# The norm stage of a fused attention and convolution kernel: group norm in halves on GpSimd, layer norm on ScalarE, stores and bias through SyncE

## The edit

GpSimd does the multiplication and the addition of the group norm, each in two halves of 4 x 128 elements. VectorE keeps the moments, takes the reciprocal of a standard deviation that ScalarE computes with a square root, forms the shift, copies one half of the transposes out of PSUM, and copies the pair bias out. ScalarE normalises all eight pieces and copies the other half out. The pair bias is made by two matmuls a step with 512 columns, with the bias weights (padded to 32 columns) as the stationary operand; it goes to a new DRAM tensor `pair_bias` and is read back at the end of the stage in the layout that the attention wants. All stores of the stage are issued by SyncE. In the diff, removed lines are left out; the old functions stand in the listing above.

```diff
+            sp.dma_start(b["wb"][:, 0:HEADS], d["wb"]).then_inc(w_in, 16)
+            pool.memset(b["wb"][:, :], 0.0).then_inc(wb_zeroed, 1)
...
+    HALF = T * P // 2
...
+        bq = [sb(f"no_bq{s}", [P, HALF]) for s in range(2)]
...
+        zp = [ctx.enter_context(nc.psum_tensor(f"no_zp{k}", [P, HALF], F32)) for k in range(4)]
+        bp = [ctx.enter_context(nc.psum_tensor(f"no_bp{k}", [P, HALF], F32)) for k in range(2)]
...
+        def run(eng, step, last):
+            turns = (NQ - 8) // RING
+            for i in range(RING):
+                step(i, i, 0)
+            with eng.Fori(0, turns) as m:
+                for u in range(RING, 2 * RING):
+                    step(m * RING + u, u, m)
+            for i in range(RING + turns * RING, last):
+                step(i, i, 0)
+        def uses(n, u, t, ring):
+            return u // ring if isinstance(n, int) else t * (RING // ring) + u // ring
+        def before(n, end):
+            return not isinstance(n, int) or n < end
         @block.sync
         def _(sp):
...
+            def load(n, u):
+                s = u % RING
                 for r in range(RQ):
                     for t in range(WT):
...
+                        of = xv[t][:, :, n * RQ + r, :] if isinstance(n, int) else xv[t][:, :, ds(n * RQ + r, 1), :].squeeze(2)
+                        sp.dma_start(xt[s][:, r * WT + t, :], of).then_inc(loaded[s], 16)
+            def store(n, u):
+                hold(sp, z0_ready, n + 1, sp_passed)
+                hold(sp, z1_ready, n + 1, sp_passed)
+                sp.dma_start(d["znt"][:, ds(n * (T * P), T * P)], zt[u % 2][:, :]).then_inc(stored[u % 2], 16)
+            def bias_store(p, k):
+                hold(sp, b_read, p + 1, sp_passed)
+                for g in range(4):
+                    sp.dma_start(d["bias"][:, ds(p * (4 * HALF) + g * HALF, HALF)], bq[k][32 * g:32 * g + HEADS, :])\
+                        .then_inc(bias_out[k], 16)
+            def step(n, u, t):
+                if before(n, NQ - RING):
+                    hold(sp, scaled, n * 2 + 2, sp_passed)
+                    load(n + RING, u + RING)
+                if u >= 1 and before(n, NQ + 1):
+                    store(n - 1, u - 1)
+                if u >= 4 and u % 2 == 0:
+                    bias_store(u // 2 - 2 if isinstance(n, int) else t * (RING // 2) + (u // 2 - 2), u // 2 % 2)
+            for n in range(RING):
+                load(n, n)
+            run(sp, step, NQ + 3)
+            for k in range(2):
+                sp.wait_ge(stored[k], NQ // 2 * 16)
+                sp.wait_ge(bias_out[k], NQ // 4 * 64)
+            rows = d["bias"].rearrange("h (b t m n) -> t h m b n", t=WT, m=BW // WT, n=N)
+            for j in range(WT):
+                for h in range(HEADS):
+                    sp.dma_start(b["nbias"][:, j, h, :], rows[j, h]).then_inc(bias_in, 16)
         @block.gpsimd
         def _(pool):
...
+            def scale(n, u, t):
+                s = u % RING
+                pool.wait_ge(loaded[s], (uses(n, u, t, RING) + 1) * (T * 16))
+                if u >= RING:
+                    pool.wait_ge(z_psum, n * 2 - 2 * (RING - 1))
+                parts = [slice(k * T // 2, (k + 1) * T // 2) for k in range(2)]
+                for of in parts:
+                    pool.tensor_tensor(xn[s][:, of, :], xt[s][:, of, :], bcast_rows(b["gn_a"][:, :], T // 2), ALU.mult)\
+                        .then_inc(scaled, 1)
+                for k, of in enumerate(parts):
+                    pool.wait_ge(scaled, n * 2 + (k + 1))
+                    pool.tensor_tensor(xn[s][:, of, :], xn[s][:, of, :], bcast_rows(b["gn_b"][:, :], T // 2), ALU.add)\
+                        .then_inc(lifted, 1)
+            pool.memset(eps[:, :], LN_EPS).then_inc(eps_ready, 1)
+            run(pool, scale, NQ)
         @block.vector
         def _(dve):
...
+            def moments(n, u):
+                s, k = u % RING, u % 2
+                for half in range(2):
+                    dve.wait_ge(lifted, n * 2 + (half + 1))
+                    for t in range(half * T // 2, (half + 1) * T // 2):
+                        last = dve.bn_stats(st[:, k, t, :], xn[s][:, t, :])
+                last.then_inc(stats_done, 1)
+                if u >= 2:
+                    dve.wait_ge(std_ready, n - 1)
+                hold(dve, stats_done, n + 1, dve_passed)
+                for t in range(T):
+                    last = dve.bn_aggr(mv[:, k, t, :], st[:, k, t, :])
+                last.then_inc(mv_ready, 1)
+            def copy_out(n, u, t):
+                k = u % 2
+                dve.wait_ge(z_psum, n * 2 + 1)
+                if u >= 2:
+                    dve.wait_ge(stored[k], uses(n, u, t, 2) * 16)
+                    dve.wait_ge(b_psum, n - 1)
+                dve.tensor_scalar(zt[k][:, 0:HALF], zp[2 * k][:, :], b["gamma"][:, :], b["beta"][:, :], ALU.mult, ALU.add)\
+                    .then_inc(z0_ready, 1)
+            def inverse(n, u):
+                k = u % 2
+                if u >= 2:
+                    dve.wait_ge(normed, n - 1)
+                dve.wait_ge(std_ready, n + 1)
+                dve.reciprocal(rstd[:, k, :], std[:, k, :]).then_inc(rstd_ready, 1)
+                dve.wait_ge(rstd_ready, n + 1)
+                dve.scalar_tensor_tensor(shift[:, k, :], mv[:, k, :, 0], -1.0, rstd[:, k, :], ALU.mult, ALU.mult)\
+                    .then_inc(shift_ready, 1)
+            def bias(p, u):
+                k = u // 2 % 2
+                dve.wait_ge(b_psum, p * 2 + 2)
+                if u >= 4:
+                    dve.wait_ge(bias_out[k], p * 32 - k * 32)
+                dve.tensor_scalar(bq[k][:, :], bp[k][:, :], -1.0, None, ALU.mult).then_inc(b_read, 1)
+            def step(n, u, t):
+                if before(n, NQ):
+                    moments(n, u)
+                if u >= 1 and before(n, NQ + 1):
+                    copy_out(n - 1, u - 1, t)
+                if before(n, NQ):
+                    inverse(n, u)
+                if u >= 3 and u % 2 == 1:
+                    bias(u // 2 - 1 if isinstance(n, int) else t * (RING // 2) + (u // 2 - 1), u - 3)
             dve.tensor_scalar(negm[:, :].rearrange("p (t m b) -> p t m b", t=WT, b=WB),
                               b["mask8"][:, :].rearrange("p (b t m) -> p t m b", t=WT, b=WB),
                               NEG, -NEG, ALU.mult, ALU.add).then_inc(neg_ready, 1)
...
+            run(dve, step, NQ + 2)
             dve.wait_ge(neg_ready, 1)
...
+            dve.wait_ge(bias_in, WT * HEADS * 16)
+            every = b["nbias"][:, :, :, :].rearrange("p j h n -> p (j h) n")
+            dve.tensor_tensor(every, every, bcast_rows(negm[:, :], WT * HEADS), ALU.add).then_inc(neg_ready, 1)
+            dve.wait_ge(neg_ready, 2)
         @block.tensor
         def _(pe):
...
+            def transposes(n, u):
+                s, k = u % RING, u % 2
+                if u >= 2:
+                    pe.wait_ge(z0_ready, n - 1)
+                    pe.wait_ge(z1_ready, n - 1)
+                pe.wait_ge(normed, n + 1)
+                for half in range(2):
+                    for t in range(T // 2):
+                        last = nc.tensor.transpose(zp[2 * k + half][:, t * P:(t + 1) * P], xn[s][:, half * (T // 2) + t, :],
+                                                   b["ident"][:, :])
+                    last.then_inc(z_psum, 1)
+            def bias(n, u, t):
+                k, of = u % 2, u // 2 % 2
+                pe.wait_ge(z0_ready, n + 1)
+                pe.wait_ge(z1_ready, n + 1)
+                if u >= 4 and k == 0:
+                    pe.wait_ge(b_read, uses(n, u, t, 2) - 1)
+                for half in range(2):
+                    lo = 32 * (2 * k + half)
+                    last = nc.tensor.matmul(bp[of][lo:lo + 32, :], b["wb"][:, :], zt[k][:, half * HALF:(half + 1) * HALF],
+                                            start=True, stop=True, tile_position=(0, lo))
+                last.then_inc(b_psum, 1)
+            def step(n, u, t):
+                if before(n, NQ):
+                    transposes(n, u)
+                if u >= 1 and before(n, NQ + 1):
+                    bias(n - 1, u - 1, t)
+            run(pe, step, NQ + 1)
         @block.scalar
         def _(act):
...
+            def deviation(n, u):
+                k = u % 2
+                act.wait_ge(mv_ready, n + 1)
+                if u >= 2:
+                    act.wait_ge(rstd_ready, n - 1)
+                act.activation(std[:, k, :], mv[:, k, :, 1], ACT.Sqrt, bias=eps[:, :]).then_inc(std_ready, 1)
+            def copy_out(n, u, t):
+                k = u % 2
+                act.wait_ge(z_psum, n * 2 + 2)
+                if u >= 2:
+                    act.wait_ge(stored[k], uses(n, u, t, 2) * 16)
+                    act.wait_ge(b_psum, n - 1)
+                act.activation(zt[k][:, HALF:2 * HALF], zp[2 * k + 1][:, :], ACT.Identity, bias=b["beta"][:, :],
```

(145 more changed lines are left out.)

## The program it belongs to

```python
# layer 0
z = _gn(x)                                   # group norm over the whole image, 32 groups
zn = _layer_norm(z, ln_gamma, ln_beta)       # per pixel, over its 128 channels
q, k, v, g = (proj(Wq), proj(Wk), proj(Wv), proj(Wg))   # each from zn
bias = transpose(zn @ Wb, (0, 3, 1, 2)) + NEG * (~single_mask)
scores = einsum('bijhc,bikhc->bihjk', q, k) / sqrt(C) + bias[:, None]
o = sigmoid(g) * einsum('bihjk,bikhc->bijhc', softmax(scores), v)
x = x + o @ Wout
# layer 1: gated 7 x 7 convolutions of the group norm of x, a scan, a projection
```

## The kernel as it stood

| what | value |
|---|---|
| median of 3 executions | 3747.33 us (3736.34 to 3752.86) |
| profiled execution, time and span | 3749.25 us, 3747.4 us |
| busy in the whole span | PE 79%, DVE 69%, ACT 59%, POOL 49% |
| busy in 200 to 300 us (inside the norm stage) | PE 68.8, DVE 92.6, ACT 37.0, POOL 72.0 us of 100 |
| first norm load issued, first load of the attention stage issued | 135.88 us, 638.25 us |
| two stores of the norm stage that follow each other | issued at 353.52 and 360.95 us: a step of 7.43 us |
| first 32 norm loads, outside the loop | issued in 20.66 us |
| granted TensorE clock in 200 to 600 us | 1.00 |

### One profiled run, no edit

The page is one execution under the profiler, slowest core; times in us unless marked ns, Lnnn a source line. Parts: engine busy times, 40 slices in busy tenths (PEclk is TensorE's granted clock), DMA queues, the critical chain, the costliest instruction groups (busy, mean ns, idle before and its releaser), DMA issues. The chain is left out here.

```text
span 3747.4 us, 98846 instructions
## 1 busy us (share of the span) xinstructions
PE 2958.4 (79%) x28695; PEld 2540.6 (68%) x28695; DVE 2568.4 (69%) x8195; ACT 2211.7 (59%) x5951; POOL 1845.7 (49%) x1899
## 2 busy tenths in 40 slices
PE   0176667999999999999999999307999898935565
PEld 0166666777777777777777777206999898934555
DVE  6899996888888888888888888485555454511222
ACT  0133333888888888888888888303555455522222
POOL 0377774445555555444444445226667565303444
PEclk9999999999999999999999999758999899968899
DMA  7444442333333333333333333328475848366654
GB/s 286 149 148 144 143 138 85 72 78 78 78 78 77 78 78 78 78 78 78 78 78 78 78 78 78 102 55 149 126 186 128 157 132 165 89 228 248 249 190 187
DMA packets 660340, 457.26 MB, mean 122 GB/s; under 512 B 312231, under 2 KB 591034, under 8 KB 652843
## 3 DMA queue, kind: packets, MB, share of 16 engines
q1 hardware_dynamic: 644062, 354.44, 37.2%
q10 hardware_dynamic: 16128, 100.67, 7.0%
HBM read 271.28 MB, written 170.15 MB: 118 GB/s over the span
## 5 line engine op out<-in xcount | busy, mean ns | idle before, releaser
L826 ACT ACTIVATE at_p<-at_p,at_top 128x256 f32<-128x256 f32 x2048 | 1016.3, 500 | 13.6 <-DVE at_top L740 3.1
L1173 PE MATMUL cv_cp<-cv_tk,cv_xc 128*128 128x96 f16 (+1 forms) x4608 | 691.4, 259 | 98.6 <-DMA cv_xl<-cv_xc 70.7
L740 DVE CUSTOM_DVE_ANT_0 at_p<-at_s,nbias 128x256 f32<-128x256 f32 x2048 | 759.7, 418 | 1.6 <-PE at_s L648 1.2
L1173 PE MATMUL cv_cp<-cv_tk,cv_xl 128*128 128x36 f16 (+1 forms) x4608 | 622.5, 220 | 9.7 <-issue 9.7
L1173 PEld LDWEIGHTS cv_cp<-cv_tk,cv_xc 128*128 128x128 f16 x4608 | 549.3, 157 | 105.2 <-issue 104.1
L662 PE MATMUL at_ptp<-ident,at_p 128*128 128x128 f32 x4096 | 587.2, 276 | 2.3 <-ACT at_p L826 2.3
L866 POOL TENSOR_TENSOR at_rb<-at_rec,half 128x256 f32<-128x256 f32 x256 | 158.0, 617 | 861.9 <-DVE at_rec L755 861.9
L1173 PEld LDWEIGHTS cv_cp<-cv_tk,cv_xl 128*128 128x128 f16 x4608 | 564.8, 154 | 9.3 <-issue 6.3
L662 PEld LDWEIGHTS at_ptp<-ident,at_p 128*128 128x128 f32 x4096 | 458.7, 141 | 88.5 <-issue 84.2
L834 ACT ACTIVATE at_pt<-at_ptp 128x512 f32<-128x512 f32 x512 | 305.8, 597 | 187.6 <-PE at_ptp L662 152.4
L1149 POOL TENSOR_TENSOR cv_raw<-cv_raw,mean 128x1024 f32<-128x1024 f32 x80 | 240.6, 3007 | 345.6 <-DMA cv_raw<-x_halo 345.6
(11 more groups left out here) (148 smaller groups left out, 6197.1 us busy)
## 6 DMA issues: line engine op xcount, KB each, us to landing
cv_raw<-x_halo SPq DMA_DIRECT2D x80, 512.0 KB, 7.1
st_x<-in_x_dram SPq DMA_DIRECT2D x8, 4096.0 KB, 12.1
no_x<-in_x_dram SPq DMA_DIRECT2D x512, 64.0 KB
zn_transposed<-no_z ACTq DMA_DIRECT2D x64, 512.0 KB, 3.2
at_znt<-zn_transposed SPq DMA_DIRECT2D x256, 128.0 KB, 2.2
at_x<-in_x_dram SPq DMA_DIRECT2D x512, 64.0 KB
x_rows<-at_x SPq DMA_DIRECT2D x512, 64.0 KB
x_halo<-at_x SPq DMA_DIRECT2D x512, 64.0 KB
```

What stands on the lines that cost most here:

```text
L740: last = dve.tensor_tensor_reduce(out=probs[u % 2][:, h, j, :], in0=s_ps[h][:, j, :], in1=b["nbias"][:, j, h, :], scale=1.0, scalar=3.0e38 ...
L826: last = act.activation(row, row, ACT.Exp, scale=-1.0, bias=top[u % 2][:, j, h:h + 1], accum_out=tot[u % 2][:, j, h:h + 1])
L1173: last = nc.tensor.matmul(to, blocks, taps, start=last is None, stop=(high == 1 and arow == 2 and side == 1))
```

## Forecast, written ahead of the run

SyncE's queue was taken to bound the norm stage at 8.9 us a step, 1.5 more than before. Over 56 looped steps +83 us, less about 15, plus about 10, made +78 us: 3825 us, range 3780 to 3865.

## Measured

Slower: a run takes 1.8% more time than it did.

| kernel | median | ratio to the kernel before, 95% interval |
|---|---|---|
| before | 3741.84 us (4 runs beside the changed kernel) | |
| changed | 3811.45 us (3802.48 to 3819.50, 4 runs) | 1.0178 (1.0160 to 1.0196) |

The changed kernel is 1.8% slower. The profiled execution took 3802.48 us with a span of 3800.5 us. From the first load of the norm stage to the first load of the attention it is 567.1 us (135.6 to 702.7) where it was 502.4 us: +64.7 us.

A forecast was written before the change was run, and what follows sets the result against it.

The forecast's parts named there:

- The engines get faster: Norm stage: by the engines alone ScalarE's loop takes about 6.4 us a step, shrinking the stage by 64 x 1.0 us.
- SyncE becomes the limit: Norm stage: SyncE's loads, store, bias stores and waits take 8.9 us a step, 1.5 more than before.
- The size: Norm stage: +83 us over 56 looped steps, about 15 back, about 10 added, +78 us in all.
- the early steps: Start of the norm stage: first steps, issued without loop arithmetic, give back about 15 us.
- reading the bias back through memory: Norm stage: fetching the pair bias back from memory adds about 10 us.
- The other side: Norm stage: loads 0.65 us apart, SyncE under 6.5 us, ScalarE's loop sets pace, about 3690 us; chance of faster 0.11.

## Looking back

### Why the prediction was right

The main cause: the change gives SyncE's queue, which then issues all transfers of the stage, more to issue than fits into a step. Already in the kernel before the queue waited for an engine for only 18.3 of 450 us; in the changed kernel it waits for none between 200 and 560 us, and a step takes 8.7 us where it took 7.43. Two runs show it from both sides. With SyncE's program written out without a loop, the same transfers, order and waits took 3701 us in place of 3811 us. And the kernel before, given only the store and four small stores every second step on SyncE, went from 3752 to 3805 us although no engine had more work than before.

- *The engines get faster.* The forecast was that by the engines alone a step would fall to 6.4 us, with ScalarE's loop as the longest. This held: with half of the loads left out, so that SyncE had time to spare, a step took 6.6 us: eight normalisations in 3.19 us, transposes in 1.97, a copy in 0.78, about 0.5 us of waiting for VectorE's shift, which the forecast had not named, and short gaps.
- *SyncE becomes the limit.* This held. The forecast sum for its queue was 8.9 us a step, and 8.7 was measured. A group of eight looped loads takes 6.4 to 6.5 us and the store 0.38; four bias stores take 1.76 every second step, and the rest lies in the gaps, where the program has its waits, increments and address arithmetic. The Trainium skill, "Perfetto Trace Analysis", section "What 'DMA-bound' means", names this case: a kernel can be bound by the issuing engine's sequencer, whose track is then solid with DMA slices. The trace agrees: DMA slices fill 15.4 of the 17.6 us of two steps, and SyncE's queue waits for nobody from 200 to 560 us.
- *The size.* The stage was forecast to grow by 78 us and grew by 64.7. Most of the difference is the step: 56 of the 64 steps are looped and cost 56 x 1.27 = 71 us, where the prediction had 83. About half of that excess is a slip in its sum: four bias stores at 0.5 us, issued every second step, make 1.0 us a step and not 1.1, so that its own terms add up to 8.8 us. All that lies outside the loop was to give 5 us back (15 from the early steps, less 10 for reading the bias back through memory) and gave back 71 - 64.7 = 6; no run parts these two terms, so their sizes stay unshown.
- *The other side.* The strongest rival had the loads issued as densely as outside a loop, 0.65 us apart, so that SyncE would need under 6.5 us, ScalarE's loop would set the pace and the kernel would take about 3690 us. In the loop they are 0.82 us apart. The run without the loop shows what the other number gives: 3701 us at 6.6 us a step, with a queue that still waited only once, for 5.2 us in 360. That is level with the engines' own 6.6 us a step.
- *The misleading wait.* In the changed kernel ScalarE and VectorE wait most for the store that frees a z buffer (a z buffer holds the finished tile of a step until it is stored), 289 us together in 360 us. With four z buffers in place of two these waits were gone and the time stayed at 3811 us: ScalarE then waited 185 us for VectorE's moments and GpSimd 157 us for the loads. The two buffers were only where the backlog of SyncE's queue showed.

### What to carry to other kernels

Count an issuing queue like an engine: number of transfers in a step, times the time from one issue to the next inside the loop, plus its waits; a queue that is nearly full makes a moved store cost its whole issue time. Where a queue is the limit, issuing from fixed addresses can be worth more than moving work between engines: here the loop cost 2.1 of 8.7 us a step. Before rebalancing engines, look whether a queue is solid, for then faster engines only wait more. When a wait for a buffer is long, ask what its releaser was itself behind: more buffers help only if the releaser had time to spare.

### What the runs showed of the hardware

- On SyncE's queue the issue time did not follow the bytes: a load of 64 KB (128 rows of 512 bytes) takes 0.616 us in the loop, a store of 512 KB 0.38 us, a bias store of four rows of 2 KB 0.27 us. What in a transfer sets it, no run parts. In the loop the next load starts 0.82 us after the last, outside it 0.65 us after, which is 1.4 us a step; with the stores and waits the loop cost 8.7 - 6.6 = 2.1 us a step and 111 us in all (3811 to 3701 us). The Trainium skill, "DMA: Bandwidth & Descriptors", section "Issuing engines are not separate DMA queues", calls the time to initiate a DMA usually small beside the DMA itself; in this case it set the pace of a whole stage.
- VectorE still has one operation with two operands in SBUF, the shift of 8 elements. It takes 0.166 us at best; its median was 0.278 us in the changed kernel, 0.368 us with SyncE's loop taken away and 1.066 us with half of the loads left out. GpSimd was equally busy in the last two (75 us of 100 from 300 to 400 us), so the difference is not how busy GpSimd is. When the shift starts fits: with half of the loads left out one started at 411.32 us, just after GpSimd's two half multiplications (411.10, 2.49 us together), and ended at 412.39 us, when the first of them was over (about 412.35). The Trainium skill, "SBUF — State Buffer", section "Who interferes with whom", says that such an operation contends with a GpSimd instruction that reads SBUF; the durations agree.
- The granted TensorE clock was 0.53 to 0.64 in the stage, a mix of its two levels, 1.2 and 2.4 GHz, where TensorE worked 43 us of 100. The transposes show it: in the changed kernel eight of them took 1.97 us at 0.50 and 1.07 us at 1.00 (at 677.99 us). The kernel before shows 1.00 in its norm stage, and yet eight transposes took 1.94 to 1.97 us there in each of its 64 steps. That 1.00 is doubtful: the first clock entry of that trace stands at 637 us, and in every trace the transposes that show 1.00 and take 1.97 us stand ahead of the first entry. By the transposes TensorE was at its lower level in the kernel before too, and the clock is not what made the changed kernel slower. The engines' own pace of 6.6 us was measured at that level for the most part (0.57 to 0.66 with half of the loads left out, 0.59 to 0.62 without SyncE's loop); by the two durations a step of ScalarE's loop at the upper level would be up to 0.9 us shorter, an estimate that no run tests.
